# Attention with three single PSUM banks for maxima and three for scores, exponentials head by head, and the mask and maximum in one VectorE instruction

## What was changed

The six banks of pair_a and pair_b are used as three single banks for maxima and other products and three for scores, each freed singly. The exponential is taken for each head by itself. In the causal stage the mask product on the maxima is gone: one VectorE instruction subtracts a mask operand from the negated product, writes the result as BF16, and takes the minimum along it. The layer norm's statistics and normalisation for a later sequence move from after steps 1 and 4 to steps 7 and 9 of 32, ahead of the addition of the output, and its transposes from steps 6 and 14 to 13 and 15.

```diff
-LN_SLOTS = (6, 14)
+LN_SLOTS = (13, 15)
...
-            mask_in = sb("mask_in", [P, 3, P], F32)
-            mask = sb("mask", [P, 3, P], BF16)
+            mask_in = sb("mask_in", [P, 2, P], F32)
+            mask = sb("mask", [P, 2, P], BF16)
+            ahead = sb("ahead", [P, S], F32)
+            masked = sb("masked", [P, RING, S], BF16)
...
-        banks = [sh.pair_a[:, 0], sh.pair_a[:, 1]]
-        ps_scores = sh.pair_b
+        banks = [sh.pair_a[:, 0], sh.pair_a[:, 1], sh.pair_b[0][:, 0]]
+        ps_scores = [sh.pair_b[0][:, 1], sh.pair_b[1][:, 0], sh.pair_b[1][:, 1]]
...
+        def score_unit(m, u, half):
+            return 2 * (B_UNITS * m + u) + 1 - half
...
+                    if unit >= RING:
+                        pe.wait_ge(a_taken, unit - RING + 1)
+                    return banks[unit % RING]
...
-                    return pe.matmul(out[:, 0:end], stack[0][rows, b % 2, 2 * g + pair, q * P:(q + 1) * P],
-                                     stack[1][rows, b % 2, 2 * g + pair, 0:end], start=True, stop=not causal)
-
-                def max_masked(unit, n):
-                    q = n // 2
-                    return pe.matmul(banks[unit % 2][:, q * P:k_end(q)], mask[:, 0], mask[:, 1], start=False, stop=True)
-
-                def scores_free(m, u):
-
-                    if u == 0:
+                    pe.matmul(out[:, 0:end], stack[0][rows, b % 2, 2 * g + pair, q * P:(q + 1) * P],
+                              stack[1][rows, b % 2, 2 * g + pair, 0:end], start=True, stop=True).then_inc(a_full, 1)
+
+                def scores(m, u, half):
+
+                    b, g, k, pair = m // G, m % G, u // 2, u % 2
+                    n = score_unit(m, u, half)
+                    if u == 0 and half == 1:
                         pe.wait_ge(max_stacked, 64 * (m + 1))
-                    if B_UNITS * m + u >= 2:
-                        pe.wait_ge(b_taken, B_UNITS * m + u - 1)
-
-                def scores(m, u, half):
-
-                    b, g, k, pair = m // G, m % G, u // 2, u % 2
+                    if n >= RING:
+                        pe.wait_ge(b_taken, n - RING + 1)
                     lo = q_start(k)
                     rows = slice(64 * half, 64 * half + K_ALL)
-                    return pe.matmul(ps_scores[u % 2][:, half, lo:S], stack[1][rows, b % 2, 2 * g + pair, k * P:(k + 1) * P],
-                                     stack[0][rows, b % 2, 2 * g + pair, lo:S], start=True, stop=not causal)
-
-                def scores_masked(u, half):
-                    lo = q_start(u // 2)
-                    return pe.matmul(ps_scores[u % 2][:, half, lo:lo + P], mask[:, 0], mask[:, 2], start=False, stop=True)
+                    ins = pe.matmul(ps_scores[n % RING][:, lo:S], stack[1][rows, b % 2, 2 * g + pair, k * P:(k + 1) * P],
+                                    stack[0][rows, b % 2, 2 * g + pair, lo:S], start=True, stop=not causal)
+                    if not causal:
+                        ins.then_inc(b_full, 1)
+
+                def scores_masked(m, u, half):
+                    n, lo = score_unit(m, u, half), q_start(u // 2)
+                    pe.matmul(ps_scores[n % RING][:, lo:lo + P], mask[:, 0], mask[:, 1], start=False,
+                              stop=True).then_inc(b_full, 1)
...
-                    pe.wait_ge(b_taken, B_UNITS * m + 2 * k + 2)
+                    pe.wait_ge(b_taken, score_unit(m, 2 * k + 1, 0) + 1)
...
-                    both = [max_scores(unit + half, n // 8, n % 8, half) for half in range(2)]
-                    if causal:
-                        both = [max_masked(unit + half, n % 8) for half in range(2)]
-                    both[0].then_inc(a_full, 1)
-                    both[1].then_inc(a_full, 1)
+                    for half in range(2):
+                        max_scores(unit + half, n // 8, n % 8, half)
...
-                        scores_free(m, u)
                         if t < last_slot(b):
 
                             m2, n = G * b + (t + LAG) // 8 + 1, (t + LAG) % 8
                             max_rows(m2, n)
-                            first = max_scores(unit, m2, n, 0)
+                            max_scores(unit, m2, n, 0)
                             scores(m, u, 1)
-                            both = scores(m, u, 0)
-                            second = max_scores(unit + 1, m2, n, 1)
-                            if causal:
-                                first = max_masked(unit, n)
-                                scores_masked(u, 1)
-                                both = scores_masked(u, 0)
-                                second = max_masked(unit + 1, n)
-                            first.then_inc(a_full, 1)
-                            both.then_inc(b_full, 1)
-                            second.then_inc(a_full, 1)
+                            scores(m, u, 0)
+                            max_scores(unit + 1, m2, n, 1)
                         else:
+                            scores(m, u, 1)
                             scores(m, u, 0)
-                            both = scores(m, u, 1)
-                            if causal:
-                                scores_masked(u, 0)
-                                both = scores_masked(u, 1)
-                            both.then_inc(b_full, 1)
+                        if causal:
+                            scores_masked(m, u, 1)
+                            scores_masked(m, u, 0)
...
-                    n = B_UNITS * m + u
-                    act.wait_ge(b_full, n + 1)
-                    if n >= PROBS:
-                        act.wait_ge(pv_made, (n - PROBS) // 2 + 1)
-                    act.activation(probs[:, u % PROBS, :, lo:S], ps_scores[u % 2][:, :, lo:S], ACT.Exp,
-                                   scale=float(HD) ** -0.5).then_inc(b_taken, 1)
+                    if B_UNITS * m + u >= PROBS:
+                        act.wait_ge(pv_made, (B_UNITS * m + u - PROBS) // 2 + 1)
+                    for half in (1, 0):
+                        n = score_unit(m, u, half)
+                        act.wait_ge(b_full, n + 1)
+                        act.activation(probs[:, u % PROBS, half, lo:S], ps_scores[n % RING][:, lo:S], ACT.Exp,
+                                       scale=float(HD) ** -0.5).then_inc(b_taken, 1)
...
-                        if t == 3 and b < B - 1:
+                        if t == OUT_SLOTS[0] and b < B - 1:
                             ln.root(act, b + 2)
...
-                        dve.tensor_reduce(neg_max[:, m % 2, q, j:j + 1], banks[(unit + half) % 2][:, 0:k_end(q)], AX.X,
-                                          ALU.max, negate=True).then_inc(a_taken, 1)
+                        end, out, got = k_end(q), neg_max[:, m % 2, q, j:j + 1], banks[(unit + half) % RING][:, 0:k_end(q)]
+                        if causal:
+                            dve.tensor_tensor_reduce(out=masked[:, (unit + half) % RING, 0:end], in0=got, in1=ahead[:, S - end:S], scale=-1.0,
+                                                     scalar=-NEG, op0=ALU.add, op1=ALU.min,
+                                                     accum_out=out).then_inc(a_taken, 1)
+                        else:
+                            dve.tensor_reduce(out, got, AX.X, ALU.max, negate=True).then_inc(a_taken, 1)
...
+                        if b < B - 1 and t == OUT_SLOTS[0]:
+                            ln.stats(dve, (b + 2) % B, b + 2)
+                        if b < B - 1 and t == OUT_SLOTS[1]:
+                            ln.normalise(dve, (b + 2) % B, b + 2)
...
-                            if t == 1:
-                                ln.stats(dve, (b + 2) % B, b + 2)
-                            if t == 4:
-                                ln.normalise(dve, (b + 2) % B, b + 2)
...
-    a["masks"] = np.stack([np.eye(P), NEG * ahead, NEG * ahead.T], 1)
+    a["masks"] = np.stack([np.eye(P), NEG * ahead.T], 1)
+    a["ahead"] = np.concatenate([np.zeros((P, S - P)), NEG * ahead], 1)
```

More of the change, by code:

```diff
@@ L1099, in _ @@
                     sp.dma_start(alibi[:], dram["alibi"]).then_inc(mask_loaded, 16)
+                    sp.dma_start(ahead[:], dram["ahead"]).then_inc(mask_loaded, 16)
                 for dst, src in ((wo, dram["wo"][layer]), (bo, dram["bo"][layer]), (den_sel, dram["den_sel"])):
@@ L1176, in use @@
                 def use(unit):
-                    if unit >= 2:
-                        pe.wait_ge(a_taken, unit - 1)
-                    return banks[unit % 2]
+                    if unit >= RING:
+                        pe.wait_ge(a_taken, unit - RING + 1)
+                    return banks[unit % RING]
                 def project(unit, b, n):
@@ L1217, in max_scores @@
                     rows = slice(64 * half, 64 * half + K_MAX)
-                    return pe.matmul(out[:, 0:end], stack[0][rows, b % 2, 2 * g + pair, q * P:(q + 1) * P],
-                                     stack[1][rows, b % 2, 2 * g + pair, 0:end], start=True, stop=not causal)
```

(29 more changed lines are left out.)

## The program it belongs to

```python
def _L0_attn_ref(x, Wq, bq, Wk, bk, Wv, bv, Wo, bo):
    q, k, v = (proj(Wq, bq), proj(Wk, bk), proj(Wv, bv))
    scores = einsum('bhqd,bhkd->bhqk', q, k) / sqrt(HD)
    scores = scores + _alibi_slopes(H)[None, :, None, None] * arange(1 - s, 1)
    scores = where(tril(ones((s, s))), scores, finfo.min)
    ctx = einsum('bhqk,bhkd->bhqd', softmax(scores), v)
    return ctx.transpose(0, 2, 1, 3).reshape(b, s, d) @ Wo + bo

x = x + 0.5 * _L0_ffn_ref(_layernorm(x), ...)
x = x + _L0_attn_ref(_layernorm(x), ...)
x = x + 0.5 * _L0_ffn_ref(_layernorm(x), ...)
x = x + 0.5 * _L1_ffn_ref(_layernorm(x), ...)
x = x + _L1_attn_ref(_layernorm(x), ...)
x = x + 0.5 * _L1_ffn_ref(_layernorm(x), ...)
```

## The kernel as it stood

| what | value |
|---|---|
| median of 3 runs | 1951.23 us (1945.05 to 1953.28) |
| profiled execution, its own time | 1944.0 us |
| its span | 1942.1 us |
| TensorE matmul busy | 1530.1 us, 79% |
| VectorE busy | 1021.4 us, 53% |
| ScalarE busy | 744.7 us, 38% |
| first and last maximum product of the causal stage's and the second stage's line (L1218) | 309.5 us, 1626.1 us |
| idle time of TensorE just before those products | 114.9 us, of it 69.8 us ended by the reduction (L1502) |
| idle time of VectorE before the reductions | 170.8 us, of it 119.2 us ended by the mask product (L1223) |

### Its profile

One profiled execution on the slowest core, in us unless ns is written; L12 is line 12 of the kernel. 1 busy time (PEld: TensorE's weight loads), 2 busy tenths in 40 slices (PEclk: granted clock), 3 DMA queues, 4 the chain that ended last, 5 costly groups with the idle time before them and its releaser, 6 DMA issues. The chain is left out here.

```text
span 1942.1 us, 28002 instructions
## 1 busy us (share of the span) xinstructions
PE 1530.1 (79%) x8876; PEld 1139.5 (59%) x8876; DVE 1021.4 (53%) x2314; ACT 744.7 (38%) x1167; POOL 520.9 (27%) x474
## 2 busy tenths in 40 slices
PE   4589945888888875989569989458888887878996
PEld 4579933444444365988467988323343433767995
DVE  5664544443434256645565644466656563565553
ACT  2334421333333432444243444105545456433441
POOL 2531354111111044322354131330111110352133
PEclk9689975888889877999688999668888999878998
DMA  4234435404040032343232352253131400322453
GB/s 168 98 96 155 134 99 62 64 4 66 2 65 2 2 116 83 128 153 107 97 113 68 115 166 74 60 67 50 18 53 15 61 7 2 104 96 72 145 155 103
DMA packets 104200, 157.58 MB, mean 81 GB/s; under 512 B 17216, under 2 KB 77904, under 8 KB 104064
## 3 DMA queue, kind: packets, MB, share of 16 engines
q1 hardware_dynamic: 85184, 109.11, 19.8%
q0 software_dynamic: 18880, 46.69, 10.2%
HBM read 75.39 MB, written 54.53 MB: 67 GB/s over the span
## 5 line engine op out<-in xcount | busy, mean ns | idle before, releaser
L1502 DVE TENSOR_REDUCE a_neg_max<-pair_a 128x1 f32<-128x512 f32 (+3 forms) x512 | 279.2, 584 | 170.8 <-PE pair_a L1223 119.2
L1423 ACT ACTIVATE a_probs<-pair_b 128x1024 f32<-128x1024 f32 (+3 forms) x256 | 218.9, 859 | 282.7 <-PE pair_b L1242 160.5
L1218 PE MATMUL pair_a<-a_k_stack,a_q_stack 62*128 62x512 f32 (+3 forms) x512 | 227.8, 490 | 114.9 <-DVE a_neg_max L1502 69.8
L1218 PEld LDWEIGHTS pair_a<-a_k_stack,a_q_stack 62*128 62x128 f32 x512 | 99.7, 208 | 271.2 <-issue 119.4
L408 POOL DMA_INDIRECT f_arena<-sorted_y,f_y_idx x128 | 123.2, 963 | 357.9 <-issue 189.5
L1237 PE MATMUL pair_b<-a_q_stack,a_k_stack 64*128 64x512 f32 (+3 forms) x512 | 173.1, 442 | 6.0 <-DMA a_q_stack<-a_max_lo 4.2
L396 POOL DMA_INDIRECT sorted_x<-rows,f_idx x128 | 127.3, 995 | 180.3 <-DVE f_idx L768 144.9
L68 PE MATMUL pair_a<-f_ws_hi,f_hid_hi 128*128 128x256 f32 x288 | 90.9, 316 | 62.9 <-DVE x L835 27.8
L68 PE MATMUL pair_b<-f_wr_hi,f_xt_hi 128*128 x384 | 137.4, 358 | 0.0
L1255 PE MATMUL bank<-a_probs,a_v_one 128*32 128x512 f32 (+3 forms) x1024 | 135.5, 605 | 2.1 <-ACT a_heads L1430 1.5
L1159 POOL TENSOR_TENSOR a_context<-a_heads,a_rden 128x512 f32<-128x512 f32 x32 | 40.9, 1277 | 358.0 <-ACT a_rden L1437 358.0
(11 more groups left out here) (216 smaller groups left out, 3593.9 us busy)
## 6 DMA issues: line engine op xcount, KB each, us to landing
f_arena<-sorted_x SPq DMA_DIRECT2D x192, 128.0 KB, 2.2
sorted_y<-f_hid SPq DMA_DIRECT2D x96, 256.0 KB, 2.1
f_arena<-in_routed SPq DMA_DIRECT2D x32, 608.0 KB, 3.7
sorted_x<-zero SPq DMA_DIRECT2D x64, 128.0 KB, 1.7
a_q_stack<-a_qk_hi SPq DMA_DIRECT2D x64, 128.0 KB, 4.2
a_k_stack<-a_qk_hi POOLq DMA_DIRECT2D x64, 128.0 KB, 4.4
f_arena<-in_shared SPq DMA_DIRECT2D x18, 384.0 KB, 3.5
a_q_stack<-a_qk_lo SPq DMA_DIRECT2D x32, 128.0 KB, 5.1
```

The lines of the kernel that those rows point to most:

```text
L1218: return pe.matmul(out[:, 0:end], stack[0][rows, b % 2, 2 * g + pair, q * P:(q + 1) * P], stack[1][rows, b % 2, 2 * g + pair, 0:end], star ...
L1423: act.activation(probs[:, u % PROBS, :, lo:S], ps_scores[u % 2][:, :, lo:S], ACT.Exp, scale=float(HD) ** -0.5).then_inc(b_taken, 1)
L1502: dve.tensor_reduce(neg_max[:, m % 2, q, j:j + 1], banks[(unit + half) % 2][:, 0:k_end(q)], AX.X, ALU.max, negate=True).then_inc(a_taken, 1)
```

## Expected

TensorE, busy about five sixths of both attention stages and otherwise waiting in a loop with VectorE, was taken as the bound. Sum: 42 + 15 - 6 - 10 = 41 us less, 1910 us; range 1878 to 1942 us.

## Measured

Change in run time: -6.4%.

The kernel after took 1827.91 us (median of 4 runs, 1824.89 to 1829.30) against 1952.26 us before: a ratio of 0.9363, 95% interval 0.9329 to 0.9397, 124 us less. The forecast was 1910 us, in a range of 1878 to 1942 us: the right way, but a third of the gain. The profiled execution took 1827.15 us, its span is 1825.3 us.

What follows compares the result with a forecast made beforehand.

Steps and rivals of the forecast that it cites:

- 15 us in the stage without a mask, from the bank alone: Attention without a mask: only the third bank helps, taking 15 us of about 50 us of TensorE idle time.
- TensorE's idle time was forecast as waits for a VectorE that is far from full: Both attention stages: TensorE busy about five sixths of the time, the rest waits in a loop with VectorE.
- 42 us in the causal stage for fewer mask products, the earlier release and the bank: Causal attention: some 0.3 us off each of about 140 steps, 42 us less.
- 6 us lost in VectorE's second operand: VectorE's maximum instruction: reading a second operand adds some 18 us to VectorE, of which perhaps 6 us show.
- 10 us lost through three score banks in place of four: Second head's score product waits for an earlier exponential: 0.3 us new wait in each of 32 passes, 10 us.
- The norm's move worth nothing: Layer norm work moved to later steps: worth about nothing in the sum.
- The rival: Causal step: fused mask-and-maximum costs twice its predecessor, VectorE sets the step, time near 1975 us; chance of slower 0.08.

## Looking back

### Why the prediction was wrong

The forecast was 41 us less, 1910 us; measured were 124 us less, 1827.91 us against 1952.26 us. **The main cause of the outcome is the third PSUM bank for the maxima and the other products that take the same banks in turn: with that bank alone taken away the kernel took 1906.66 us, 79 us more.** The bank gave 38 us in the causal stage and 44 us in the stage without a mask. The kernel without it was not run beside the kernel after; beside it, on the same chip, a kernel with three banks that differs from the kernel after by the mask alone took 1827.20 us, which is 79 us less as well.

Of the 82 us by which the two attention stages beat the sum, 39 lie in the stage without a mask, 27 in the causal stage and 16 in two losses that did not come.

- **15 us in the stage without a mask, from the bank alone, taken out of some 50 us of TensorE's idle time.** This is the step that failed: the term was mis-sized. The whole stage gained 54 us (417.2 to 363.1), 44 of them by the bank. The idle time went as the forecast had it: the bank took 13 us off it (42.0 to 28.9 us). What the term left out is the busy time, as if that were fixed: the same 1385 matmuls had 296.2 us of it with two banks and 268.7 us with three. One part is the clock, 0.92 against 0.96, by the two levels some 15 of the 28 us (an estimate: 54 and 24 us at the lower level, half of the difference). I take the rest to be overlap. A score product on rows 0 to 63 of the array and a maximum product on rows 64 to 125 ran side by side with three banks: both started at 1310.66 us, and the next product came 0.43 us later, as it did behind a lone one; with two banks the second maximum of that step went out late and alone, 0.59 us after the first. The two parts were not measured apart.
- **TensorE's idle time was forecast as waits for a VectorE that is far from full.** VectorE was, on the mean; but in the steps themselves the wait had a second side. With two banks VectorE worked 2.57 us and ran dry for 0.73 us in every two steps of 3.30 us, while TensorE multiplied by v; with three it waited 0.22 to 0.49 us, and two steps took 2.97 us. The Trainium skill, Perfetto Trace Analysis, Optimization Strategy, says that the same gap repeating for a stretch can mean too little PSUM for the next tile; this trace agrees, with 67.9 us of weight loads waiting on reductions with two banks against 32.3 us with three.
- **The clock was not in the sum.** From before to after it rose from 0.86 to 0.90 (0.88 in a second profile) in the causal loop and from 0.91 to 0.96 in the other; by the two levels that is worth some 20 us in each, an estimate. So the shorter waits came with a clock gain of like size. By the Trainium skill, TensorE: Matmul & The Clock Gate, A second HAM failure mode: psum-queue depth-cycling, frequent short idling between matmul groups that cycle through PSUM banks made the clock swing between its levels in one BF16 kernel; the lower clock with two banks without a mask fits that. The causal loop fits it less: with two banks and the rest of the change its idle time fell from 57.0 to 32.8 us, and the clock stayed at 0.85.
- **42 us in the causal stage for fewer mask products, the earlier release and the bank.** The stage gained 68.7 us, and with three banks the first two were not needed for it. With the mask of the maxima put back on TensorE, products and late release both, the kernel took 1827.20 us and the stage 343.7 us against 341.8, no more than the kernel after within the 3 us by which two profiles of that kernel differ. With two banks the rest of the change, mask and norm, was worth 30.6 us there and 12.7 us in the stage without a mask; the difference, some 18 us, is what the mask's move can have given while only two banks were there (worked out from two stages, not run by itself). The third bank hides the late release.
- **6 us lost in VectorE's second operand.** The fused instruction costs 687 ns for 512 columns, as the plain reduction does with the mask back on TensorE (687). What it adds is an 82 ns read of the accumulator, 18.8 us in all, and that runs beside its neighbours: VectorE's total in the causal loop was 145.0 us, and 144.4 us with the plain reduction. Nothing of it showed.
- **10 us lost through three score banks in place of four.** The wait is there: in the loop without a mask, weight loads of score products waited 23.7 us for an exponential. But with two maximum banks, three score banks freed by head and four freed in pairs took 1906.66 and 1904.02 us, the same. The Trainium skill's advice that, where ScalarE or VectorE is not saturated but makes another engine idle, breaking up an instruction may finish work sooner (Perfetto Trace Analysis, Optimizing Scalar/DVE Operations) brought no time of its own here; what it allowed was to free the bank.
- **The norm's move worth nothing.** With it undone the kernel took 1836.88 us, 9 us more, and the two stages 20 us more by the profiles. In the kernel before, statistics between two steps made a maximum product wait 1.57 us; beside the output products they are hidden.
- **The rival** (a fused instruction of twice the cost, 1975 us) did not occur: 687 ns against 687.

Not tried: a kernel with three maximum banks and nothing else of the change, since beside four score banks, the bank of the products with v and that of the transposes none of the eight is left for it; a third bank for the maxima alone and not for the projections and output products that share these banks; and the clock held fixed, so that its 15 to 20 us per stage stay an estimate.

### What to carry to other kernels

In a loop where TensorE fills banks that VectorE drains, and TensorE has long work of another kind in between, count the banks first: one more lets VectorE work through that stretch, and a bank can be had by splitting a pair of banks so that each half is freed singly, even where the split itself gains nothing, as here. Size such a gain by what TensorE's whole loop could be, busy time and granted clock included, not by the idle time alone. Before moving short matmuls off TensorE, see whether the loop still waits after the other changes: 256 of them came back here at no cost that shows.

### What the runs showed of the hardware

- Short BF16 matmuls were free twice. 232 and 254 more of them in the causal loop left the time of the kernel at 1827.20 and 1830.29 us (without them 1827.91, in another set of runs, and 1831.02, on the same chip), with a granted clock of 0.94 and 0.92 where the kernel without them had 0.90 and 0.88. In the second pair the 32 products of the denominators took 722 ns each with the additional matmuls and 854 ns without. That the clock pays for them was not isolated.
- The fused mask and minimum, reading float32 from PSUM and from SBUF and writing BF16, took 687 ns for 512 columns, as the plain reduction that reads PSUM alone. The 82 ns read of the accumulator starts with the next fused instruction and overlaps it: VectorE's total was 145.0 us against 144.4 with the plain reduction.
- The busy time of one and the same list of 1385 matmuls was 296.2 us with two banks and 268.7 us with three; 13 us of idle time went with it.
- A matmul on partitions 0 to 63 and one on 64 to 125, into different banks, ran side by side: both start at 1310.66 us, and the next matmul follows 0.43 us later, as it does behind a lone one (1363.39 to 1363.82 us).
